# A graph-attention layer in fp32: the first loads reordered, the second unit's projection moved up front, and the last unit's product finished by halves

## The chip, the cores and the metric

One Trainium2 chip, one of its cores. The time is device microseconds of one execution, as the median of three runs. Lower is better.

## The reference, cut to what matters

For each of 8 graphs of 1024 nodes with 256 features, the layer computes

```python
q = x @ Wq.T;  k = x @ Wk.T;  v = x @ Wv.T          # [8, 1024, 256]
rel = adj.T * (q @ k.T)                              # [8, 1024, 1024]
rel = rel / norm(rel, axis=2)                        # each row by its length
out = layernorm(x + rel @ v)                         # over the 256 features
```

`adj` is symmetric, 1024 by 1024, and holds zeros and ones. Everything is float32.

## The kernel before, in words

Queries and keys are never formed. With G = Wq^T Wk, computed once, y = x G (as its transpose) is formed for a half graph, and a tile of scores is x times y. The work is cut into 16 **units**: unit u is half a graph, 512 nodes. It has 2 tiles of **y** (`project_y`), 8 tiles of **scores** (128 nodes by the unit's 512, `scores`), 8 steps of **rel_x** that multiply a masked score tile with x and add it into the two PSUM banks `zt0` and `zt1` (one for each half `d` of the 256 features), and 4 pieces of **finish**, which multiply `zt` with Wv and give 128 rows of the result each.

For precision every operand of a product is split in a high part and a rest, `_hi` and `_lo`: ScalarE copies to `_hi`, VectorE (or GpSimd for x, `xn` and `xt`) subtracts to get `_lo`. A product is then three matmuls, hi*hi, hi*lo and lo*hi, so a tile of y or scores and a step of rel_x are 6 matmuls of 512 columns each. Scores and y share four PSUM banks, the **ring**: a tile may be written when the tile four places ahead of it has been split (`lo_done`).

The order on every engine is written by hand. On VectorE a score tile goes `mask` (times adj), then, after ScalarE's `rel_hi` copy and its square, `rel_split` (the `_lo`); only then comes the next tile's mask. The squares are added on GpSimd (`add_square`), then summed by column (`column_sums`), folded by a small matmul (`norms`) and raised to -0.5 on GpSimd, to give `rnorm`. The previous unit's last two rel_x steps, its norms and its finish stand between the current unit's scores; so does the y of the next unit. VectorE adds x and takes the layernorm's statistics, ScalarE normalises two units later (`normalise`). The first two and the last two units are written out, those between are a loop of four.

SP issues all loads and stores on one queue, in program order. x comes in three forms: transposed into `raw` (for y and scores), by rows into `raw` (to be split for rel_x), and by rows into `xo` (for the residual, overwritten by the result). At the start SP issues Wq, Wk, the two halves of graph 0's xT, adj 0 to 3; then it waits until raw is split and issues x by rows, Wv, and adj 4 to 7. TensorE runs some small matmuls on zeros before and behind G (`keep_warm`, counts `WARM`). After the last unit's rel_x come norms, and four finish pieces in a row.

Of the kernel before, what the change touches and what calls it, by code (L numbers as in the profile page):

```python
# [24 lines left out]
WARM = (6, 7)  # L25
# [5 lines left out]
assert PEEL + BODY * TRIPS == UNITS - 2  # L31

# [43 lines left out]
def build(nc, x, xT, adj, wq, wk, wvT, out):  # L76
    ctx = ExitStack()
    with ctx:
# [24 lines left out]
        wq_sb = sb("wq_sb", [P, KT, D])  # L103
        wk_sb = sb("wk_sb", [P, KT, D])
# [3 lines left out]
        fold_raw = sb("fold_raw", [P, P])  # L108
# [74 lines left out]
        def unit_rows(t, u):  # L183
            return t[bass.ds(u * HALF, HALF), :].rearrange("(t p) d -> p t d", p=P)
# [3 lines left out]
        xT_rows = xT.rearrange("b d n -> (b d) n")  # L188
# [22 lines left out]
        def _(sp):  # L211
            def load_xt(c, rows):
                sp.dma_start(raw[c][:, :].rearrange("p (k n) -> p k n", k=KT),
                             rows[:, c * HALF:(c + 1) * HALF].rearrange("(k p) n -> p k n", p=P)
                             ).then_inc(raw_in[c], 16)

            def load_xn(c, r0):
                sp.dma_start(raw[c][:, :].rearrange("p (m d) -> p m d", m=NT),
                             x_rows[bass.ds(r0 + c * HALF, HALF), :].rearrange("(m p) d -> p m d", p=P)
                             ).then_inc(raw_in[c], 16)  # L220
# [7 lines left out]
            def load_adj(m):  # L228
                sp.dma_start(adj_sb[:, m, :], adj[m * P:(m + 1) * P, :]).then_inc(adj_in[m], 16)
# [15 lines left out]
            def next_xt(u, c):  # L245

                if not at(u, UNITS - 2):
                    sp.wait_ge(xn_lo_done, u * 2 + (2 * c + 2))
                    load_xt(c, xT_rows[bass.ds(u * (D // 2) + D, D), :])

            def next_xn(u, c):
                if not at(u, LAST):
                    sp.wait_ge(xt_lo_done, u * 2 + 2 * c)
                    load_xn(c, u * HALF + HALF)

            def unit(u, k):
# [16 lines left out]
            for n in range(NT):  # L273
# [4 lines left out]
                r0 = LAST * HALF + n * P  # L278
                sp.dma_start(out_rows[r0:r0 + P, :], xo[1][:, n, :]).then_inc(stored[1], 16)
# [4 lines left out]
        def _(pe):  # L284
# [603 lines left out]
```

## Time and profile before

| | |
|---|---|
| median of three runs | 471.87 us (469.08 to 472.05) |
| the profiled execution's own time | 473.93 us |
| its span, first to last instruction | 472.2 us |
| TensorE matmul busy | 454.1 us, 96% |
| weight loads / VectorE / ScalarE / GpSimd busy | 81% / 62% / 50% / 54% |
| TensorE clock granted, mean | 0.983 |
| first matmul of y | at 11.08 us |
| a unit of the loop | 27.53 us |
| last normalise of the last unit | starts at 468.63 us |

The profile's page gives busy shares over the whole span. Here they say that TensorE is the bound of nearly all of it. The timeline and the stretches, shown further below, say where it is not.

### The profile page before, as it was taken

The page shows a single profiled execution, that of the slowest core. Times are in us where ns is not written, and L with a number is a line of the kernel's source. Part 1 is how long each engine was busy: PE and PEld are TensorE (multiplying, and loading weights), DVE is VectorE, ACT ScalarE, POOL GpSimd, SP SyncE. Part 2 cuts the span into 40 slices and gives each one's busy share as a digit, 9 for nine tenths or more (in the row PEclk, how much of TensorE's full clock was granted, in tenths as well). Part 3 has the DMA queues.
Part 4 walks back from the last instruction along what each step waited for, and adds up shares of the span by engine and source line. Part 5 has one row for each costly group of instructions (what it writes and reads, how often), then busy time and mean ns, then how long its engine had stood idle before and what let it go on. Part 6 is the DMA issues. An engine that isn't in the chain of part 4 may idle for free.

```text
span 472.2 us, 7259 instructions
## 1 busy us (share of the span) xinstructions
PE 454.1 (96%) x2162; PEld 382.3 (81%) x2162; DVE 290.7 (62%) x635; ACT 237.1 (50%) x450; POOL 255.0 (54%) x221
## 2 busy tenths in 40 slices
PE   6889999999999999999999999999999999999974
PEld 5668888888888888888888888888888888887854
DVE  2355666657666665666666576666656666665654
ACT  3453445555465545546455554655455464554540
POOL 2085564756557455665547565574556655464442
PEclk9889999999999999999999999999999999999996
DMA  7924011412123140330313121231403303020201
GB/s 254 346 90 133 2 46 43 136 45 80 56 70 109 47 133 0 119 103 21 112 44 133 44 82 51 67 110 44 133 0 126 96 28 107 1 91 0 90 29 60
DMA packets 31731, 38.77 MB, mean 82 GB/s; under 512 B 1248, under 2 KB 26592, under 8 KB 31712
## 3 DMA queue, kind: packets, MB, share of 16 engines
q1 hardware_dynamic: 31712, 38.54, 24.9%
q8 instruction: 9, 0.15, 0.1%
q14 instruction: 10, 0.08, 0.1%
HBM read 30.15 MB, written 8.39 MB: 82 GB/s over the span
## 4 chain that ended last, share of the span: by engine, by line
PE 88%; DVE 3%; ACT 3%; issue 2%; DMA 2%; POOL 1%; SPq 0%; POOLq 0%; DVEq 0%
PE ring L286 44%; PE zt L286 35%; PE fin L286 9%; DMA raw<-xT 2%; DVE ring L675 1%; ACT rel_hi L440 1%; POOL sqsum L603 1%; ACT sq L491 1%; DVE xo L731 1%; ACT xo L505 0%; DVE zt_lo L659 0%; DVE rel_lo L659 0%; DVE stats L736 0%; DVE xt_lo L659 0%; POOL xn_lo L618 0%
## 5 line engine op out<-in xcount | busy, mean ns | idle before, releaser
L603 POOL TENSOR_TENSOR sqsum<-sqsum,sq 128x512 f32<-128x512 f32 x112 | 145.0, 1295 | 170.9 <-ACT sq L491 170.9
L440 ACT ACTIVATE rel_hi<-ring 128x512 fp32r<-128x512 f32 x128 | 76.6, 598 | 210.4 <-DVE ring L675 210.4
L659 DVE TENSOR_TENSOR rel_lo<-ring,rel_hi 128x512 fp32r<-128x512 f32 x128 | 88.5, 691 | 122.8 <-ACT sq L491 117.0
L286 PE MATMUL zt<-rel_hi,xn_hi 128*128 128x512 f32 x256 | 101.4, 396 | 2.8 <-POOL xn_lo L618 1.8
L286 PE MATMUL ring<-y_hi,xt_hi 128*128 128x512 f32 x256 | 100.4, 392 | 1.4 <-DVE y_lo L659 1.4
L286 PE MATMUL zt<-rel_hi,xn_lo 128*128 128x512 f32 x256 | 100.3, 392 | 0.0
L286 PE MATMUL zt<-rel_lo,xn_hi 128*128 128x512 f32 x256 | 100.3, 392 | 0.0
L286 PE MATMUL ring<-y_lo,xt_hi 128*128 128x512 f32 x256 | 100.2, 392 | 0.0
L286 PE MATMUL ring<-y_hi,xt_lo 128*128 128x512 f32 x256 | 99.8, 390 | 0.0
L675 DVE TENSOR_TENSOR ring<-ring,adj_sb 128x512 f32<-128x512 f32 x128 | 88.0, 688 | 14.0 <-PE ring L286 13.3
L491 ACT ACTIVATE sq<-ring 128x512 f32<-128x512 f32 x112 | 66.6, 595 | 0.0
L286 PEld LDWEIGHTS zt<-rel_hi,xn_hi 128*128 128x128 f32 x256 | 48.2, 188 | 13.6 <-issue 3.4
L286 PEld LDWEIGHTS ring<-y_hi,xt_hi 128*128 128x128 f32 x256 | 48.5, 189 | 11.3 <-DVE y_lo L659 2.1
L286 PEld LDWEIGHTS zt<-rel_hi,xn_lo 128*128 128x128 f32 x256 | 48.3, 189 | 10.2
L286 PEld LDWEIGHTS ring<-y_hi,xt_lo 128*128 128x128 f32 x256 | 48.2, 188 | 10.3
L286 PEld LDWEIGHTS zt<-rel_lo,xn_hi 128*128 128x128 f32 x256 | 48.2, 188 | 9.5
L286 PEld LDWEIGHTS ring<-y_lo,xt_hi 128*128 128x128 f32 x256 | 48.3, 189 | 8.9
L286 PE MATMUL fin<-wv_hl,zt_hi 128*128 128x256 f32 x256 | 49.2, 290 | 3.2 <-DVE zt_lo L659 3.2
L286 PEld LDWEIGHTS fin<-wv_hl,zt_hi 128*128 128x128 f32 x256 | 43.5, 199 | 5.8 <-DVE zt_lo L659 3.3
L731 DVE SCALAR_TENSOR_TENSOR xo<-fin,rnorm,xo 128x256 f32<-128x256 f32 x64 | 28.6, 469 | 22.0 <-POOL rnorm L590 11.6
L618 POOL TENSOR_TENSOR xn_lo<-raw,xn_hi 128x512 fp32r<-128x512 f32 x32 | 41.7, 1306 | 0.0
L505 ACT ACTIVATE xo<-xo,shift,rstd 128x256 f32<-128x256 f32 x62 | 32.1, 595 | 10.3 <-DVE shift L758 8.1
(54 smaller groups left out, 477.3 us busy)
## 6 DMA issues: line engine op xcount, KB each, us to landing
raw<-xT SPq DMA_DIRECT2D x16, 512.0 KB, 3.9
raw<-x SPq DMA_DIRECT2D x16, 512.0 KB, 3.5
xo<-x SPq DMA_DIRECT2D x16, 512.0 KB, 3.5
out<-xo SPq DMA_DIRECT2D x15, 512.0 KB, 3.0
adj_sb<-adj SPq DMA_DIRECT2D x8, 512.0 KB, 9.1
out<-xo SPq DMA_DIRECT2D x4, 128.0 KB, 2.1
wq_sb<-wq SPq DMA_DIRECT2D x1, 256.0 KB, 2.9
wk_sb<-wk SPq DMA_DIRECT2D x1, 256.0 KB, 3.1
```

The source lines that it names most:

```text
L286: return nc.tensor.matmul(o, l, r, start=start, stop=stop)
L440: return nc.scalar.activation(dst, src, ACT.Copy)
L491: nc.scalar.activation(dst[:, :], ring[s_bank(u, k, j)][:, :], ACT.Square).then_inc(squared, 1)
L505: nc.scalar.activation(t, t, ACT.Identity, bias=shift[kw % 2][:, n:n + 1], scale=rstd[kw % 2][:, n:n + 1]).then_inc(normalised, 1)
L603: nc.gpsimd.tensor_tensor(sqsum[h][:, :], sqsum[h][:, :], sq[(ADDS * h + j - 1) % 2][:, :], ALU.add).then_inc(added, 1)
L618: nc.gpsimd.tensor_tensor(xn_piece(xn_lo, i), raw_xn(i), xn_piece(xn_hi, i).bitcast(F32), ALU.subtract).then_inc(xn_lo_done, 1)
L659: return nc.vector.tensor_tensor(dst, src, hi.bitcast(F32), ALU.subtract)
L675: nc.vector.tensor_tensor(t, t, adj_sb[:, j, (k % 2) * HALF:(k % 2 + 1) * HALF], ALU.mult).then_inc(masked, 1)
L731: nc.vector.scalar_tensor_tensor(t, fin_of(n), rnorm[h][:, n:n + 1], t, ALU.mult, ALU.add).then_inc(x_added, 1)
```

## The change

Five things are done.

1. **Layout and order of the first loads.** The host lays out Wq and Wk as one array, Wv, adj and xT so that each partition reads one run (4 KB; 2 KB for Wv). The nodes of a half graph are permuted for this: row 4p+t of the half is partition p, place t; adj's rows and columns are permuted alike, and x, residual and stores are addressed as `(p t)` in place of `(t p)`. SP issues Wq and Wk in one DMA, then the two halves of xT, then waits until the first half has landed, and issues adj 0, x of unit 0 into `xo`, adj 1, adj 2, x of unit 1, adj 3, Wv (a buffer of its own) and adj 4 to 7.
2. **x of graph 0 is split from the residual's buffers** `xo`, so the two loads by rows into `raw` and the wait ahead of them go. ScalarE and GpSimd split the first two pieces ahead of unit 0's work.
3. **y of units 0 and 1 up front**: 4 tiles in a row ahead of unit 0's scores. Unit 0 then has no y between its scores. The first tile of each pair waits for its pieces one at a time, and ScalarE and VectorE handle the first piece of xT ahead of G's split. 4 small matmuls stand behind G in place of 7.
4. **The last unit by halves**: its last two score tiles are neighbours; rel_x of tiles 3 to 7 is done for `zt0` mostly ahead of `zt1`; finish runs as eight half pieces, into the ring's banks, those of `zt0` first. On VectorE the other tiles' statistics are woven between the adds.
5. In the last unit `norms` of the unit before stands behind rel_x 0, and `shift_of`, which releases the previous unit's four normalise steps on ScalarE, stands ahead of the last `rel_split` and no longer behind the column sums.

The diff, cut:

```diff
-WARM = (6, 7)
+WARM = (6, 4)
+def s_place(u, j):
+    if at(u, 0):
+        return KT + j
+    return j if at(u, LAST) else S_PLACE[j]
 def s_order(u, j):
-    return u * TILES + KT + (j if at(u, LAST) else S_PLACE[j])
+    return u * TILES + (KT + s_place(u, j))
 def y_order(w, e):
-    return e if at(w, 0) else w * TILES + (KT - TILES + Y_PLACE[e])
+    return w * KT + e if before(w, 2) else w * TILES + (KT - TILES + Y_PLACE[e])
...
         def unit_rows(t, u):
-            return t[bass.ds(u * HALF, HALF), :].rearrange("(t p) d -> p t d", p=P)
+            return t[bass.ds(u * HALF, HALF), :].rearrange("(p t) d -> p t d", p=P)
...
-            sp.dma_start(wq_sb[:, :, :], wq.rearrange("(k p) d -> p k d", p=P)).then_inc(wqk_in, 16)
-            sp.dma_start(wk_sb[:, :, :], wk.rearrange("(k p) d -> p k d", p=P)).then_inc(wqk_in, 16)
+            sp.dma_start(wqk_sb[:, :, :, :], wqk[:, :, :, :]).then_inc(wqk_in, 16)
             for c in range(2):
-                load_xt(c, xT[0])
-            for m in range(4):
-                load_adj(m)
-            sp.wait_ge(xt0_lo_done, 2)
-            load_xn(0, 0)
-            sp.wait_ge(xt0_lo_done, 4)
-            load_xn(1, 0)
-            sp.dma_start(wv_raw, wvT.rearrange("(k p) d -> p k d", p=P)).then_inc(wv_in, 16)
+                load_xt(c, 0)
+
+            sp.wait_ge(raw_in[0], 16)
+            load_adj(0)
+            load_x(0, 0)
+            load_adj(1)
+            load_adj(2)
+            load_x(1, 1)
+            load_adj(3)
+            sp.dma_start(wv_raw[:, :, :], wvT[:, :, :]).then_inc(wv_in, 16)
             for m in range(4, MT):
                 load_adj(m)
...
                 for d in range(KT):
+                    first = before(w, 2) and e == 0
+                    if first:
+                        if at(w, 0) and d == 0:
+                            pe.wait_ge(g_hi_done, 1)
+                        pe.wait_ge(xt_hi_done, 2 * w + d + 1)
                     mm(o, g_hi[:, d, e_], xh[:, d, n_], d == 0, False)
+                    if first:
+                        pe.wait_ge(xt0_lo_done, 2 * w + d + 1)
                     mm(o, g_hi[:, d, e_], xl[:, d, n_], False, False)
+                    if first and at(w, 0) and d == 0:
+                        pe.wait_ge(g_lo_done, 1)
                     last = mm(o, g_lo[:, d, e_], xh[:, d, n_], False, d == KT - 1)
...
-                if has_p:
+                if has_p and not at(u, LAST):
                     norms(p)
                 rel_x(u, k, 0)
+                if at(u, LAST):
+                    norms(p)
...
-            project_y(0, 0, 0)
-            project_y(0, 0, 1)
+            for w in range(2):
+                for e in range(KT):
+                    project_y(w, w, e)
             run_units(pe, unit)
-            rel_x(LAST, LAST % BODY, 6)
-            rel_x(LAST, LAST % BODY, 7)
-            norms(LAST)
-            for n in range(NT):
-                finish(LAST, n)
+            u, k = LAST, LAST % BODY
+            for m in (3, 4, 5, 6):
+                rel_x(u, k, m, (0,))
+            rel_x(u, k, 3, (1,))
+            rel_x(u, k, 7, (0,))
+            for m in (4, 5, 6):
+                rel_x(u, k, m, (1,))
+            norms(u)
+            rel_x(u, k, 7, (1,))
+            pe.wait_ge(zt_lo_done, u * KT + 1)
+            for n in range(3):
+                project(u, n, 0)
+            pe.wait_ge(zt_lo_done, u * KT + 2)
+            project(u, 0, 1)
+            project(u, 1, 1)
+            project(u, 3, 0)
+            project(u, 2, 1)
+            project(u, 3, 1)
...
                 mask(u, k, 7)
+                if at(u, LAST):
+                    shift_of(u - 1, kp)
                 rel_split(u, k, 7)
...
             column_sums(w, kw)
-            shift_of(UNITS - 2, 0)
             column_hi(w)
             column_lo(w)
-            for d in range(KT):
-                zt_split(w, d)
+            zt_split(w, 0)
             wait_norm(w)
             keep_own(w)
             norm_squares(w)
+            zt_split(w, 1)
             for n in (0, 2):
                 add_x(w, kw, n)
+                tile_stats(w, kw, n)
                 add_x(w, kw, n + 1)
-                tile_stats(w, kw, n)
                 tile_stats(w, kw, n + 1)
```

How it moves instructions, at three places. ScalarE's queue from the start to the second score tile, before (`g_hi` is G's copy, `xt_hi` the pieces of xT, `y_hi` the y tiles, `xn_hi` x by rows, `rel_hi` and `sqsum` the first score tile):

```order
L440 ACTIVATE g_hi<-fin 128x512
L440 ACTIVATE xt_hi<-raw 128x512 x4
L440 ACTIVATE fold<-fold_raw 128x128
L440 ACTIVATE y_hi<-ring 128x512 x2
L440 ACTIVATE rel_hi<-ring 128x512
L491 ACTIVATE sqsum<-ring 128x512
L440 ACTIVATE xn_hi<-raw 128x512 x2
```

The same place in the changed kernel:

```order
L477 ACTIVATE xt_hi<-raw 128x512
L477 ACTIVATE g_hi<-fin 128x512
L477 ACTIVATE xt_hi<-raw 128x512 x3
L477 ACTIVATE fold<-sqsum 128x128
L477 ACTIVATE y_hi<-ring 128x512 x4
L477 ACTIVATE xn_hi<-xo 128x512 x2
L477 ACTIVATE rel_hi<-ring 128x512
L534 ACTIVATE sqsum<-ring 128x512
```

One piece of xT stands ahead of G's copy, and four y tiles and two pieces of x stand ahead of the first score tile.

VectorE's queue in unit 0 of the changed kernel, from the y tiles to the mask of unit 1's first tile (L720 is the mask, L703 the splits, `wv_hl` Wv's):

```order
L703 TENSOR_TENSOR y_lo<-ring,y_hi 128x512 x4
L720 TENSOR_TENSOR ring<-ring,adj_sb 128x512
L703 TENSOR_TENSOR rel_lo<-ring,rel_hi 128x512
...
L703 TENSOR_TENSOR rel_lo<-ring,rel_hi 128x512
L703 TENSOR_TENSOR wv_hl<-wv_raw,wv_hl 128x2x256
L720 TENSOR_TENSOR ring<-ring,adj_sb 128x512
L703 TENSOR_TENSOR rel_lo<-ring,rel_hi 128x512
```

Before, one y_lo stood behind the third rel_lo and one behind the sixth. Now unit 0 is eight pairs of mask and split with Wv's split behind the fourth.

VectorE's queue at the end of the last unit, before:

```order
L675 TENSOR_TENSOR ring<-ring,adj_sb 128x512
L659 TENSOR_TENSOR rel_lo<-ring,rel_hi 128x512
L696 TENSOR_REDUCE colsum<-sqsum 128x16
L752 SCALAR_TENSOR_TENSOR shift<-meanvar,rstd 128x4
L703 CAST colsum_hl<-colsum 128x16
L659 TENSOR_TENSOR colsum_hl<-colsum,colsum_hl 128x16
L659 TENSOR_TENSOR zt_lo<-zt,zt_hi 128x512 x2
L713 COPY_PREDICATED own_sum<-own_quad,fin 128x32
```

and in the changed kernel:

```order
L720 TENSOR_TENSOR ring<-ring,adj_sb 128x512
L797 SCALAR_TENSOR_TENSOR shift<-meanvar,rstd 128x4
L703 TENSOR_TENSOR rel_lo<-ring,rel_hi 128x512
L741 TENSOR_REDUCE colsum<-sqsum 128x16
L748 CAST colsum_hl<-colsum 128x16
L703 TENSOR_TENSOR colsum_hl<-colsum,colsum_hl 128x16
L703 TENSOR_TENSOR zt_lo<-zt,zt_hi 128x512
L758 COPY_PREDICATED own_sum<-own_quad,fin 128x32
L764 TENSOR_REDUCE normsq<-own_sum 128x4
L703 TENSOR_TENSOR zt_lo<-zt,zt_hi 128x512
```

The shift has moved ahead of the last rel_lo, and the second zt_lo behind the norm.

## Rows read from the trace of the kernel before

**Rows 1.** Page, busy us (share) xcount; DMA issues: xcount, KB each, us to landing.

```profile
PE 454.1 (96%) x2162; PEld 382.3 (81%) x2162; DVE 290.7 (62%) x635; ACT 237.1 (50%) x450; POOL 255.0 (54%) x221
...
raw<-xT SPq DMA_DIRECT2D x16, 512.0 KB, 3.9
raw<-x SPq DMA_DIRECT2D x16, 512.0 KB, 3.5
```

**Rows 2.** Stretch of one unit: length; PE, PEld, DVE, ACT, POOL busy (x); clock, DMA, GB/s.

```profile
42.60:70.13 27.53, 27.53 (x134) 23.24 (x134) 16.72 (x38) 12.20 (x23) 13.26 (x12) 1.00 0.19 59
```

**Rows 3.** Timeline, start: start us, us, engine line op out<-in xcount [idle before <-releaser].

```profile
4.38 2.56 PE L286 MATMUL fin<-wk_sb,wq_sb 128*128 128x256 f32 x8
...
6.98 0.60 ACT L440 ACTIVATE g_hi<-fin 128x512 fp32r<-128x512 f32 x1 [4.90 <-PE fin L286]
...
8.98 1.15 ACT L440 ACTIVATE xt_hi<-raw 128x512 fp32r<-128x512 f32 x2 [1.41 <-DMA raw<-xT]
9.64 2.60 DVE L659 TENSOR_TENSOR xt_lo<-raw,xt_hi 128x512 fp32r<-128x512 f32 x4 [1.34 <-ACT xt_hi L440]
...
11.08 0.48 PE L286 MATMUL ring<-xt_hi,g_hi 128*128 128x512 f32 x1 [2.58 <-DVE xt_lo L659]
...
16.85 0.50 PE L286 MATMUL ring<-y_hi,xt_hi 128*128 128x512 f32 x1 [1.41 <-DVE y_lo L659]
```

**Rows 4.** Timeline of unit 1: first score tile, its mask, the second zt_lo, rel_x 0.

```profile
42.44 0.39 PE L286 MATMUL ring<-y_hi,xt_hi 128*128 128x512 f32 x1
...
44.00 0.70 DVE L675 TENSOR_TENSOR ring<-ring,adj_sb 128x512 f32<-128x512 f32 x1 [1.40 <-PE ring L286]
...
50.93 0.68 DVE L659 TENSOR_TENSOR zt_lo<-zt,zt_hi 128x512 fp32r<-128x512 f32 x1
...
51.98 0.48 PE L286 MATMUL zt<-rel_hi,xn_hi 128*128 128x512 f32 x1
```

**Rows 5.** Timeline of unit 0.

```profile
18.64 0.70 DVE L675 TENSOR_TENSOR ring<-ring,adj_sb 128x512 f32<-128x512 f32 x1 [1.83 <-PE ring L286]
...
21.16 0.69 DVE L675 TENSOR_TENSOR ring<-ring,adj_sb 128x512 f32<-128x512 f32 x1
...
25.77 0.54 PE L286 MATMUL zt<-rel_hi,xn_hi 128*128 128x512 f32 x1 [1.84 <-POOL xn_lo L618]
...
29.32 1.20 DVE L659 TENSOR_TENSOR wv_hl<-xo,wv_hl 128x512 fp32r<-128x512 f32 x1
```

**Rows 6.** Stretches of 1 us, columns as in rows 2.

```profile
3.00:4.00 1.00, 1.00 (x6) 1.00 (x6) 0.00 (x0) 0.00 (x0) 0.70 (x3) 1.00 0.83 290
4.00:5.00 1.00, 1.00 (x5) 0.68 (x4) 0.00 (x0) 0.00 (x0) 0.66 (x3) 1.00 0.47 121
...
14.00:15.00 1.00, 1.00 (x4) 0.62 (x2) 0.24 (x1) 0.00 (x0) 0.00 (x0) 0.50 0.99 318
...
27.00:28.00 1.00, 1.00 (x4) 0.81 (x3) 0.49 (x1) 0.48 (x1) 1.00 (x1) 0.50 0.00 0
```

**Rows 7.** Timeline of the last unit.

```profile
437.22 0.47 PE L286 MATMUL zt<-rel_hi,xn_hi 128*128 128x512 f32 x1 [0.98 <-DVE zt_lo L659]
...
451.72 0.69 DVE L659 TENSOR_TENSOR rel_lo<-ring,rel_hi 128x512 fp32r<-128x512 f32 x1 [1.16 <-ACT sq L491]
...
452.95 1.02 POOL L595 TENSOR_TENSOR rstd<-var_eps,minus_half 128x4 f32<-128x4 f32 x1
...
454.24 0.69 DVE L659 TENSOR_TENSOR rel_lo<-ring,rel_hi 128x512 fp32r<-128x512 f32 x1 [1.22 <-ACT sq L491]
...
456.34 2.07 ACT L505 ACTIVATE xo<-xo,shift,rstd 128x256 f32<-128x256 f32 x4 [2.20 <-DVE shift L752]
...
460.27 0.79 PE L286 MATMUL fin<-wv_hl,zt_hi 128*128 128x256 f32 x2 [3.19 <-DVE zt_lo L659]
...
463.23 0.88 DVE L731 SCALAR_TENSOR_TENSOR xo<-fin,rnorm,xo 128x256 f32<-128x256 f32 x2 [2.70 <-PE fin L286]
...
468.63 0.73 DVE L765 TENSOR_SCALAR xo<-xo,meanvar,rstd 128x256 f32<-128x256 f32 x2 [0.81 <-POOL rstd L595]
```

More of the change, by code:

```diff
@@ L344, in scores, with rel_x @@
                 last.then_inc(tile_full, 1)
-            def rel_x(w, kw, m):
+            def rel_x(w, kw, m, ds=range(KT)):
                 h = kw % 2
@@ L362, in rel_x @@
                         last.then_inc(z_full, 1)
-                if m in (1, 3, 5):
+                if m in (1, 3, 5) and not at(w, LAST):
                     last.then_inc(xn_used, 1)
@@ L384, in finish, with project @@
                     pe.wait_ge(own_kept, w + 1)
+                for d in range(KT):
+                    project(w, n, d)
+            def project(w, n, d):
                 n_ = slice(n * P, (n + 1) * P)
-                o = fin_of(n)
-                for d in range(KT):
-                    mm(o, zt_hi[:, d, n_], wv_hl[:, d, 0, :], d == 0, False)
-                    mm(o, zt_hi[:, d, n_], wv_hl[:, d, 1, :], False, False)
-                    last = mm(o, zt_lo[:, d, n_], wv_hl[:, d, 0, :], False, d == KT - 1)
-                last.then_inc(fin_full, 1)
+                o = fin_of(w, n)
+                mm(o, zt_hi[:, d, n_], wv_hl[:, d, 0, :], d == 0, False)
+                mm(o, zt_hi[:, d, n_], wv_hl[:, d, 1, :], False, False)
+                last = mm(o, zt_lo[:, d, n_], wv_hl[:, d, 0, :], False, d == KT - 1)
+                if d == KT - 1:
+                    last.then_inc(fin_full, 1)
             def unit(u, k):
@@ L422, in unit @@
                 scores(u, k, 6)
+                if at(u, LAST):
+                    scores(u, k, 7)
+                    return
                 rel_x(u, k, 3)
@@ L553, in unit @@
                 square(u, k, 7)
-            for e in range(KT):
-                split_y(0, 0, e)
+            for w in range(2):
+                for e in range(KT):
+                    split_y(w, w, e)
+            for i in range(2):
+                split_xn(0, 0, i)
             run_units(act, unit)
@@ L649, in unit @@
                 add_square(u, k, 7)
+            for i in range(2):
+                split_xn(0, 0, i)
             run_units(pool, unit)
@@ L770, in unit @@
                 w, kw = u + 1, (k + 1) % BODY
-                has_p, has_q, has_w = not at(u, 0), not before(u, 2), not at(u, LAST)
+                has_p, has_q, has_w = not at(u, 0), not before(u, 2), not (at(u, 0) or at(u, LAST))
                 mask(u, k, 0)
@@ L835, in unit @@
                 mask(u, k, 7)
+                if at(u, LAST):
+                    shift_of(u - 1, kp)
                 rel_split(u, k, 7)
-            for e in range(KT):
-                y_split(0, 0, e)
+            for w in range(2):
+                for e in range(KT):
+                    y_split(w, w, e)
             dve.wait_ge(zeros_done, 2)
@@ L845, in _ @@
             column_sums(w, kw)
-            shift_of(UNITS - 2, 0)
             column_hi(w)
             column_lo(w)
-            for d in range(KT):
-                zt_split(w, d)
+            zt_split(w, 0)
             wait_norm(w)
```

152 lines of the change are left out of this document (76 added, 76 removed).

## The prediction

> **What bounds the kernel now.** I read the page's busy shares first: TensorE is busy 96% of the span [rows 1]. Then the stretch of one unit: 27.53 us long, 27.53 us of matmul, clock 1.00 [rows 2]. So the loop has no hole and nothing off TensorE can shorten it. It is 18 tiles of six 512-column matmuls (8 scores, 8 rel_x, 2 y) and the finish; six matmuls take 1.36 us (six starts 0.227 apart), 24.5 in all, which leaves 3.0 for finish and norm. What can be won lies ahead of the loop and behind it. The timelines of both ends show it.
>
> Start: the first y starts at 11.08 because xT lands late (ScalarE waited 1.41 for it, to 8.98) [rows 3]. Unit 1's scores start at 42.44 [rows 4]; up to there 18 tiles, 24.5 us, are done, so 42.44 - 11.08 - 24.5 = 6.9 us are lost behind the first y: waits of 1.41 [rows 3] and 1.84 [rows 5], and two stretches of about 3 us at half the clock, 1.2 GHz: 12.3 to 15.3 and 26.1 to 29.1, two of their slices in [rows 6]. Each costs about 1.5.
>
> End: rel_x ends at about 456.6 (12 tiles and the finish, 16.3 and 2.9, behind the 437.22 of [rows 7]), but the first Wv matmul starts at 460.27, since ScalarE was held by four normalise steps from 456.34 until 458.4 [rows 7] before it could copy `zt`. Then 24 Wv matmuls, the adds from 463.23, and the last normalise at 468.63 [rows 7].
>
> **The start, step by step.** G's matmuls started at 4.38 as the second weight load landed. One DMA of the same bytes in its place I leave at 4.38: g done at 6.94, as 6.98 for its copy shows [rows 3].
>
> First half of xT (call its landing R). Ahead of it in the queue are 512 KB of weights, before as now. Adj no longer follows it before it has landed. Between 3 and 4 us the queue moved 290 GB/s, between 4 and 5 only 121 [rows 6]. Had it kept 290 from 2 us on, the 1.05 MB would be there at 5.6; before it was there at 8.96. These are the bounds. I take 6.8, nearer the lower, since nothing is queued with it but the second half of xT.
>
> Row size weighed against the trace: 512 KB of xT in 2 KB rows took 3.9 us to land and x in 1 KB rows 3.5 [rows 1], so in the loop shorter rows were no slower. The Trainium skill (DMA: Bandwidth & Descriptors, Specifications) asks for only 512 B or more for line rate; by it 4 KB rows buy nothing, here or in the loop, and the trace agrees for the loop. I charge nothing to row size in the loop. If row size was not what made 121 GB/s either, R stays near 8.96: that is a rival below.
>
> With R = 6.8: ScalarE's piece 0 (0.6) to 7.45, G's copy (0.60) to 8.05, piece 1 to 8.6 by the durations of [rows 3]. VectorE at 0.65 each: xt_lo 0 to 8.15, g_lo to 8.8, xt_lo 1 to 9.5. TensorE's y starts at 8.1, waits for g_lo and for xt_lo 1, and ends its fifth matmul's wait at 9.55. Two matmuls and three tiles later, 0.45 + 4.08, unit 0's scores start: **S = 14.1**. The second half of xT needs to be split by then only for the third tile (at 11.4): pieces 2 and 3 end at 10.1 and 10.8, so it is hidden.
>
> Unit 0 has no y now: 14 tiles, 19.0 us. x by rows is split ahead (ScalarE twice 0.6 behind the y copies, GpSimd twice 1.3), done at S + 3.8, needed at S + 5.4: the 1.84 wait [rows 5] goes. The cover of the loads: adj 0 is issued at R and has half of xT ahead of it; at only 290 GB/s [rows 6] 512 KB take 1.8, so it lands at 10.4, x at 12.2, adj 1 at 14.0, adj 2 at 15.8, x of unit 1 at 17.6, adj 3 at 19.4. The masks want adj at 15.6, 18.1, 20.6 and 23.1, ScalarE x at 14.7 and 19.9: over 2 us to spare everywhere. Without that cover each us of lateness would move the whole kernel by one.
>
> **What is late next**: VectorE's chain. A tile's mask, ScalarE's copy and square, and the rest come every 2.52 us (18.64 to 21.16) [rows 5]; the chain cannot overlap tiles. Before, y tiles between the scores gave it time; now eight tiles follow in a row, with Wv's split, 1.1 us beside GpSimd [rows 5]. Masks stand at S + 1.45, then 4.0, 6.5, 9.0, 12.7, 15.2, 17.7, 20.2; unit 1's first mask at S + 22.7, though its tile is full at S + 20.4. TensorE itself loses 0.2 at rel_x 5. In unit 1, rel_x 0 needs zt_lo; from the mask (44.00) to that rel_x takes 7.7 at the least: 50.93 + 0.68 + 0.1 [rows 4]. The last unit, which has no y to fill the time, waits there already, 0.98 [rows 7]. So it may start at S + 22.7 + 7.75 = S + 30.45, and TensorE arrives at S + 19.04 + 0.2 + 9.54 = S + 28.8: **a new wait of 1.65**, 1.85 with the 0.2. Bounds: 0.6 (Wv's split hidden) and 3.0.
>
> **The clock.** Drops followed the idle stretches of 2.58 and 1.84, none followed 0.98 [rows 3, 5, 7] (the 1.41 ended as a slow stretch did and shows nothing). My 1.65 is nearest to 1.84, so I count one drop: 3 us at half speed [rows 6], + 1.5. The Trainium skill (TensorE: Matmul & The Clock Gate, Part 1) says that how many matmuls run cold varies from run to run of one kernel. If the gate does not close here, the sum is 1.5 less. In the first y the waits are some 0.5 and 0.5, far under 1.84, and I count none.
>
> Unit 2 starts, before, at 42.44 + 27.53 = 69.97. After: 14.1 + 19.04 + 27.53 + 1.85 + 1.5 = 64.0. **Gain 5.95.**
>
> **The loop**: 14 units' matmuls are the same. 0.
>
> **The end, in times of before.** Up to the end of rel_x 2, 447.05 (456.58 less 7 tiles), nothing moves: norms and shift stand elsewhere, hidden. (The wait of 0.98 stays: rel_x 0 waits for zt_lo as before.) Two score tiles to 449.77; three half steps of 0.68 to 451.8; the fourth needs rel_lo 6, done at 452.4; then to 453.85; `zt0`'s last half step needs rel_lo 7 (454.24 + 0.69), so it ends at 455.9. This order adds waits of 0.7 and 1.2, and rel_x of `zt1` ends at 458.65, 1.9 later than before. The shift now follows rstd (452.95 + 1.02) at once, so ScalarE's four normalise steps run 454.2 to 456.3 (2.07) [rows 7]; `zt0` is copied by 456.8, its zt_lo there at 457.5; `zt1` by 459.3, zt_lo at 460.0. Nine half-piece matmuls of `zt0` fill the wait; three more and the first piece is full at 460.6. rnorm: norms at 457.8, 1.8 of VectorE and GpSimd, 459.6, hidden. The adds start at 460.65 for 463.23: **gain 2.6**. From the add to the last normalise it was 5.4 (463.23 to 468.63) and is VectorE's own chain, so it stays; even with a cold clock the third piece is full before its add. Bounds 1.2 (half the waits grow) and 3.2 (no rel_lo wait).
>
> **Sum.** 5.95 + 0 + 2.6 = 8.55. The profiled execution's own time is 473.93, so 465.4. The median of the runs shown is 471.87, 2.06 lower; against it: **463.3 us**.
>
> **Rivals.**
> A. The clock does not drop at the new wait, because it is shorter than 1.84 or by phase: 463.3 - 1.5 = **461.8**. For it: my wait is between 0.98 and 1.84. Against: an error of 0.2 decides.
> B. xT lands as late as before, R = 8.96: ScalarE and VectorE start 2.15 later, S = 16.2, **465.4**. For it: the slow second of 121 GB/s came before adj could matter much; against: adj's four issues lay in the queue from 2.8 on.
> C. Both rel_lo waits at the end grow and `zt1`'s matmuls go cold: gain there 1.2, and a second cold stretch in the first y: 463.3 + 1.4 + 1.5 = **466.2**.
> D. Slower than before: the loop loses its cover. From zt_lo's end (51.61) to rel_x 0 (51.98) there are only 0.37 us of room per unit [rows 4]. If loads and stores in 4 KB runs stretch ScalarE's and VectorE's 7.7 us chain, every unit waits. It decides above 0.37 us, and it must exceed that by 8.55 / 14 = 0.6, so 1.0 us or 13% on the chain, to eat the gain; at 1.4 us: 463.3 + 14 x 1.03 = **477.7**. Against it: adj's 4 KB rows were landing from 13 us on (the DMA engines 0.99 busy at 14 to 15 [rows 6]), and VectorE's masks behind that took 0.70 and 0.69, the one at 44.00 0.70 [rows 4, 5].
> That the change does not do what it says is excluded by the order of its instructions.
>
> **Chances.** Forecast 0.38, A 0.30, B 0.17, C 0.11, D 0.04. The range: the runs shown spread by 2.8 below their median, so A with the lower bound of the new wait gives 458.5; B with one more drop gives 467. **458.5 to 467.** A measurement of this kernel tells about 1% (4.7 us) from no change. Faster by over 1%, below 467.2: 0.9 (the forecast, A, B, and half of C). Within 1%: 0.07. Slower: 0.03.
>
> **What would show it.** Right: xT's first copy on ScalarE near 6.8, first y near 8.1, unit 0's scores near 14.1, no wait for xn_lo, one wait of 1 to 2.5 us on DVE zt_lo in unit 1 with the clock at 0.5 behind it, stretches of a unit at 27.53, four normalise steps ahead of the zt copies at the end, first add 4.4 to 5 us before the last store is issued. Wrong: a y that starts past 10; any wait of TensorE on adj; unit stretches above 27.6; zt copies still behind the normalise by over 1 us; a drop of the clock in the first y.

## The result, and the profile after

The changed kernel takes 464.80 us, the median of four runs (463.88 to 464.91). The kernel before took 470.48 beside it (four runs, 468.95 to 472.05). The ratio is 0.9875, with an interval of 0.9829 to 0.992: 5.7 us less. The forecast was 463.3, in a range of 458.5 to 467. The profiled execution's own time is 464.72, its span 463.0; against 473.93 and 472.2 that is 9.2 us less in both. Why the two profiles differ by more than the medians is explained below.

The page of the kernel after, busy shares and two of its DMA issues, beside [rows 1]:

```profile
PE 449.6 (97%) x2156; PEld 377.7 (82%) x2156; DVE 291.0 (63%) x635; ACT 237.2 (51%) x450; POOL 255.1 (55%) x221
...
raw<-xT SPq DMA_DIRECT2D x16, 512.0 KB, 3.3
raw<-x SPq DMA_DIRECT2D x14, 512.0 KB, 3.2
```

TensorE has 6 small matmuls fewer, and its busy time fell by 4.5 us. That is mostly the clock: a slow microsecond of [rows 6] is as fully busy as a fast one, but shows 4 matmuls, where one at full speed in *end_only* below shows 6. The timeline of the start (start, length, engine, line, operation; in brackets the idle time before and what ended it), beside [rows 3]:

```profile
4.33 3.36 PE L294 MATMUL fin<-wqk_sb 128*128 128x256 f32 x8
...
5.56 0.63 ACT L477 ACTIVATE xt_hi<-raw 128x512 fp32r<-128x512 f32 x1 [3.49 <-DMA raw<-xT]
...
7.73 0.60 ACT L477 ACTIVATE g_hi<-fin 128x512 fp32r<-128x512 f32 x1 [1.54 <-PE fin L294]
...
8.38 0.50 PE L294 MATMUL ring<-xt_hi,g_hi 128*128 128x512 f32 x1
```

xT is split from 5.56 on (8.98 before), and the first y starts at 8.38 for 11.08. But look at what ScalarE waits for at 7.73: for G. The first piece of xT had been there for two microseconds and copied for 1.5. Later on, unit 0's first score, TensorE's waits up to unit 2, unit 2's first score, and the stretch in which the second of them is paid, beside [rows 4]:

```profile
14.37 0.39 PE L294 MATMUL ring<-y_hi,xt_hi 128*128 128x512 f32 x1
...
32.42 0.50 PE L294 MATMUL zt<-rel_hi,xn_hi 128*128 128x512 f32 x1 [0.21 <-DVE rel_lo L703]
...
44.96 0.47 PE L294 MATMUL zt<-rel_hi,xn_hi 128*128 128x512 f32 x1 [1.34 <-DVE zt_lo L703]
...
62.95 0.39 PE L294 MATMUL ring<-y_hi,xt_hi 128*128 128x512 f32 x1
```

The loop, by stretches (window, its length, busy time and count of PE, PEld, DVE, ACT and POOL, granted clock, DMA share, GB/s), beside [rows 2]; and above it the two microseconds with the new wait:

```profile
44.00:46.00 2.00, 1.04 (x5) 0.89 (x6) 1.37 (x3) 1.58 (x3) 0.58 (x1) 1.00 0.00 0
```
```profile
60.50:88.00 27.50, 27.50 (x135) 23.21 (x134) 17.54 (x39) 15.18 (x31) 17.29 (x14) 1.00 0.22 77
```

Every microsecond of a unit is a matmul, as before. The clock behind the new wait is 1.00: no drop followed it. The last unit, beside [rows 7]:

```profile
430.20 0.47 PE L294 MATMUL zt<-rel_hi,xn_hi 128*128 128x512 f32 x1 [1.00 <-DVE zt_lo L703]
...
445.46 0.50 PE L294 MATMUL zt<-rel_hi,xn_hi 128*128 128x512 f32 x1 [0.40 <-DVE rel_lo L703]
...
447.18 2.08 ACT L548 ACTIVATE xo<-xo,shift,rstd 128x256 f32<-128x256 f32 x4
...
447.98 0.50 PE L294 MATMUL zt<-rel_hi,xn_hi 128*128 128x512 f32 x1 [0.87 <-DVE rel_lo L703]
...
449.16 0.58 ACT L477 ACTIVATE zt_hi<-zt 128x512 fp32r<-128x512 f32 x1
...
451.65 0.39 PE L294 MATMUL ring<-wv_hl,zt_hi 128*128 128x256 f32 x2
...
453.22 0.50 PE L294 MATMUL ring<-wv_hl,zt_hi 128*128 128x256 f32 x2 [0.35 <-DVE zt_lo L703]
...
453.88 0.48 DVE L776 SCALAR_TENSOR_TENSOR xo<-ring,rnorm,xo 128x256 f32<-128x256 f32 x1 [0.71 <-PE ring L294]
...
459.15 0.73 DVE L810 TENSOR_SCALAR xo<-xo,meanvar,rstd 128x256 f32<-128x256 f32 x2 [0.81 <-POOL rstd L639]
```

**Where the 9.2 us of the profiles came from.** rel_x 0 of the last unit starts at 430.20 for 437.22, so 7.0 were won ahead of it. The loop gave nothing: from rel_x 0 of unit 1 to that of the last unit it takes 385.24 us before (51.98 to 437.22) and after (44.96 to 430.20). From there to the last normalise it is 28.95 for 31.41, so 2.5 at the end. The stores behind it take 3.85 for 3.57, but 3.59 in a second profile of the changed kernel, so these 0.3 are not the change's. Of the 7.0, 2.70 is the earlier first y. How much of the other 4.3 is clock is measured by the run *end_only* below.

### The profile page after: what moved, and what is told of

Read it like the earlier page. It is cut to its first block, busy times and chain, and to the rows that moved or that the text cites. A ratio compares the mean times of both kernels' runs of the same rounds, so it can differ in the third digit from the quotient of the medians.

```text
span 463.0 us, 7234 instructions
## 1 busy us (share of the span) xinstructions
PE 449.6 (97%) x2156; PEld 377.7 (82%) x2156; DVE 291.0 (63%) x635; ACT 237.2 (51%) x450; POOL 255.1 (55%) x221
## 4 chain that ended last, share of the span: by engine, by line
PE 86%; DVE 5%; ACT 4%; issue 2%; POOL 1%; POOLq 0%; DVEq 0%
PE ring L294 43%; PE zt L294 34%; PE fin L294 9%; DVE ring L720 2%; ACT rel_hi L477 2%; ACT sq L534 1%; DVE rel_lo L703 1%; POOL sqsum L647 1%; DVE xo L776 1%; DVE zt_lo L703 1%; DVE stats L781 0%; POOL rstd L639 0%; ACT zt_hi L477 0%; DVE wv_hl L703 0%; ACT sqsum L534 0%
## 5 line engine op out<-in xcount | busy, mean ns | idle before, releaser
L703 DVE TENSOR_TENSOR rel_lo<-ring,rel_hi 128x512 fp32r<-128x512 f32 x128 | 88.6, 692 | 121.2 <-ACT sq L534 115.7
L720 DVE TENSOR_TENSOR ring<-ring,adj_sb 128x512 f32<-128x512 f32 x128 | 88.1, 688 | 10.2 <-PE ring L294 9.7
L294 PE MATMUL fin<-wv_hl,zt_hi 128*128 128x256 f32 x240 | 44.2, 282 | 0.0
L294 PEld LDWEIGHTS fin<-wv_hl,zt_hi 128*128 128x128 f32 x240 | 39.1, 190 | 2.5
L776 DVE SCALAR_TENSOR_TENSOR xo<-fin,rnorm,xo 128x256 f32<-128x256 f32 x60 | 27.0, 470 | 18.8 <-POOL rnorm L634 11.6
L662 POOL TENSOR_TENSOR xn_lo<-raw,xn_hi 128x512 fp32r<-128x512 f32 x28 | 36.3, 1295 | 0.0
L654 POOL TENSOR_TENSOR xt_lo<-raw,xt_hi 128x512 fp32r<-128x512 f32 x28 | 36.3, 1295 | 0.0
```

The costliest lines, as they stand in the source:

```text
L294: return nc.tensor.matmul(o, l, r, start=start, stop=stop)
L654: nc.gpsimd.tensor_tensor(xt_piece(xt_lo[nb], i), raw_xt(i), xt_piece(xt_hi[nb], i).bitcast(F32), ALU.subtract).then_inc(xt_lo_done, 1)
L662: nc.gpsimd.tensor_tensor(xn_piece(xn_lo, i), raw_xn(u, i), xn_piece(xn_hi, i).bitcast(F32), ALU.subtract).then_inc(xn_lo_done, 1)
L703: return nc.vector.tensor_tensor(dst, src, hi.bitcast(F32), ALU.subtract)
L720: nc.vector.tensor_tensor(t, t, adj_sb[:, j, (k % 2) * HALF:(k % 2 + 1) * HALF], ALU.mult).then_inc(masked, 1)
L776: nc.vector.scalar_tensor_tensor(t, fin_of(w, n), rnorm[h][:, n:n + 1], t, ALU.mult, ALU.add).then_inc(x_added, 1)
```

## The experiments

All times are medians, and ratios are to the kernel before, measured beside each: it took 469.69 beside *start_only*, *end_only*, *adj_at_once* and *short_rows*, 472.21 beside *wv_moved*, *both_moved*, *y1_in_unit0* and *x_split_late*, and 469.88 beside *weights_short*, *shift_only*, *after_again* and *best*.

**The start alone.** The last unit's order on TensorE, VectorE and in `norms` and `shift_of` is that of before.

```diff
-            for m in (3, 4, 5, 6):
-                rel_x(u, k, m, (0,))
...
+            rel_x(LAST, LAST % BODY, 6)
+            rel_x(LAST, LAST % BODY, 7)
+            norms(LAST)
+            for n in range(NT):
+                finish(LAST, n)
```

> The changed kernel with the end of the kernel before (rel_x tile by tile, finish in four whole pieces, shift behind the column sums). Theory 'the two ends are independent and add': the changed kernel's whole gain at the start stands, 7.0 us of span (unit 2 starts near 62.95 instead of 69.97), the end costs what it cost before: span 472.2 - 7.0 = 465.2, own time about 466.9. Rival 'the end absorbs the start', since the last unit's VectorE chain is the limit there: less than 5 us of gain would be left.

465.78 us (465.42 to 466.14), ratio 0.9913 (0.9881 to 0.9946). TensorE waits 3.19 again ahead of the Wv matmuls, and they run cold, as this stretch and its clock of 0.50 show:

```profile
454.00:456.00 2.00, 2.00 (x11) 2.00 (x11) 0.55 (x2) 0.00 (x0) 0.18 (x1) 0.50 0.00 0
```

So the start brings most of it. The profile's own time is 465.98, where 466.9 was expected. From rel_x 0 of the last unit to the last normalise it takes 30.54, for 31.41 in before with the same instructions: the slow stretch ends at about 456.7 here, ahead of the last four Wv matmuls, and in before behind all of them.

**The end alone**: before's loads, layout and first units, the last unit of the change.

```diff
-            project_y(0, 0, 0)
...
+            for m in (3, 4, 5, 6):
+                rel_x(u, k, m, (0,))
```

> The kernel before with the changed end alone. Theory 'they add': 2.2 us less span than before, 470.0, with the first add at 460.9 and the last normalise at 466.2 in times of before. Rival 'the end's order only pays with the rest': within 1 us of before.

469.0 us (467.41 to 470.7), 0.9973 (0.9944 to 1.0002): by the medians no gain clear of the noise, where 2.2 us were expected, though its last unit takes 28.96 from rel_x 0 to the last normalise, as the changed kernel's. The surprise is in the start, which has before's instructions and before's waits, 1.93, 1.41 and 1.84, and no slow stretch at all. TensorE's row and the stretch behind it, beside the 25.77 of [rows 5] and the 27:28 of [rows 6] at a clock of 0.50:

```profile
24.36 0.47 PE L288 MATMUL zt<-rel_hi,xn_hi 128*128 128x512 f32 x1 [1.84 <-POOL xn_lo L642]
```
```profile
26.00:27.00 1.00, 1.00 (x6) 0.81 (x6) 0.08 (x1) 0.89 (x2) 0.72 (x1) 1.00 0.40 39
```

From the first y to rel_x 0 of the last unit it takes 423.19 (11.01 to 434.20), and in before's profile 426.14 (11.08 to 437.22): **two clock drops cost 2.95 us.** The run *shift_only* below, again with before's start, has one of the two and takes 424.77 (10.73 to 435.50): none, one and two drops are 1.58 and 1.37 apart. The same instructions may have them or not. All runs of before for which a clock is recorded fall in three groups by time and mean clock: 468.5 to 470.3 us at 0.990 to 0.992, 471.5 to 472.7 mostly at 0.986 to 0.988, and 473.4 to 474.6 at 0.983 or 0.984. The profiled one, 473.93 at 0.983, is of the third. That these are none, one and two drops at the start fits, but was seen only where there is a profile.

**Adj not held back.** The four first adj loads are issued right behind xT.

```diff
-            sp.wait_ge(raw_in[0], 16)
-            load_adj(0)
-            load_x(0, 0)
-            load_adj(1)
...
+            for m in range(4):
+                load_adj(m)
+            load_x(0, 0)
+            load_x(1, 1)
```

> The changed kernel, but SP issues adj 0 to 3 right behind xT without waiting for its first half, then x of units 0 and 1, Wv, adj 4 to 7; rows of 4 KB stay. Theory 'order': adj in the queue slowed xT, so xT's first piece is split near 8 to 9 again instead of 5.6, y starts near 10 and the time is 1.5 to 2.5 us longer than the changed kernel's. Rival 'row length': xT lands within 0.5 us of 5.6 and, since G is done only at 7.7, the time does not change.

464.37 us (463.97 to 464.55), 0.9882 (0.985 to 0.9914). Piece 0 of xT is split at 5.99, later than the change's 5.56 but near the 5.91 of its second profile, and still 3.0 earlier than before. The queue carried 426 GB/s between 4 and 5 us where [rows 6] have 121:

```profile
5.99 0.63 ACT L474 ACTIVATE xt_hi<-raw 128x512 fp32r<-128x512 f32 x1 [3.92 <-DMA raw<-xT]
```
```profile
4.00:5.00 1.00, 0.71 (x4) 0.41 (x3) 0.00 (x0) 0.00 (x0) 0.68 (x3) 1.00 1.05 426
```

With the weights in one load of 4 KB rows, adj queued right behind xT thus costs nothing that stands out of the spread, as the expectation's rival had it.

**Short rows in the new order**: weights in two loads of 1 KB rows, xT in 2 KB rows.

```diff
-            sp.dma_start(wqk_sb[:, :, :, :], wqk[:, :, :, :]).then_inc(wqk_in, 16)
+            for q in range(2):
+                sp.dma_start(wqk_sb[:, q, :, :], wqk[q, :, :, :].rearrange("k p d -> p k d")).then_inc(wqk_in, 16)
...
+                             xT_rows[bass.ds(r0 * KT + c * D, D), :].rearrange("(k p) n -> p k n", p=P)
```

> The changed kernel with its order of issue, but Wq and Wk in two loads of 1 KB rows and all of xT in 2 KB rows, as before. Theory 'order': xT's first piece is split within 0.5 us of 5.6 and the time stays within 0.3 us. Rival 'row length': it is split between 7 and 9, as before (8.98), y starts 0 to 2 us later. A third: both count, each gives a part of the 3.4 us.

465.38 us (465.12 to 465.76), 0.9909 (0.9877 to 0.9941). Piece 0 comes at 7.71, between the change's and the 8.63 to 8.98 of the three profiles with before's start. So the expectation's third case holds, both count. The slow microsecond is back:

```profile
4.00:5.00 1.00, 0.98 (x4) 0.65 (x3) 0.00 (x0) 0.00 (x0) 0.68 (x3) 1.00 0.49 143
```

**Only the weights in short rows**; the first half of the diff above, xT in 4 KB rows.

> The changed kernel with Wq and Wk in two loads of 1 KB rows, xT in 4 KB rows. Theory 'what is ahead in the queue counts, so the 1 KB rows delay xT': its first piece is split near 7.0 to 7.7, as with all rows short (7.71). Rival 'xT's own 2 KB rows made it late': near 5.6. In both cases the time stays within 0.5 us of 464.6, since G is done only after 7.

465.19 us (464.43 to 465.56), 0.9884 (0.9839 to 0.9929), 0.8 more than the changed kernel beside it, where under 0.5 was expected. Piece 0 is as late as with all rows short:

```profile
4.00:5.00 1.00, 0.99 (x6) 0.64 (x5) 0.00 (x0) 0.00 (x0) 0.65 (x3) 1.00 0.54 165
```
```profile
4.46 1.99 PE L295 MATMUL fin<-wqk_sb 128*128 128x256 f32 x8
...
7.78 0.63 ACT L478 ACTIVATE xt_hi<-raw 128x512 fp32r<-128x512 f32 x1 [5.70 <-DMA raw<-xT]
...
8.95 0.50 PE L295 MATMUL ring<-xt_hi,g_hi 128*128 128x512 f32 x1 [1.60 <-ACT g_hi L478]
```

So xT's own rows do nothing; the form of the **weights** ahead of it in the queue does, 2.2 us. The weights themselves are there as early as ever: G starts at 4.46, and at 4.33 to 4.74 with one load. It is xT behind them that is late. The second load's issue puts xT's issue 0.56 later, which may be part of it. One load of 1 KB rows wasn't tried, so whether two loads or short rows make the rest stays open. The bound of the first y, at 8.95, is xT here: G is done at 6.45, but its copy on ScalarE stands behind the late piece of xT. It is only 0.6 later than the change's, since there G, done at 7.69, was the bound.

**Wv's rest moved** on VectorE, from behind `rel_lo` 3 to between the mask and the rest of tile 4, where VectorE waits for ScalarE's square.

```diff
                 mask(u, k, 4)
                 if has_p:
                     tile_stats(p, kp, 0)
+                if at(u, 0):
+                    dve.wait_ge(wv_hi_done, 1)
+                    to_lo(wv_hl[:, :, 1, :], wv_raw[:, :, :], wv_hl[:, :, 0, :]).then_inc(wv_lo_done, 1)
```

> The changed kernel with Wv's split moved on VectorE from behind rel_lo 3 to between mask 4 and rel_lo 4, where VectorE waits 1.22 us for ScalarE. Theory 'the new wait in unit 1 comes from VectorE's chain, which Wv's split makes 1.1 us longer': the waits of TensorE at rel_x 5 of unit 0 (0.4) and at rel_x 0 of unit 1 (1.5) fall to 0 and 0.4, unit 2 starts 1.5 us earlier, and the time is 1.5 us less than the changed kernel's (463.1). Rival 'TensorE waits for the zt copies on ScalarE': the wait stays.

463.31 us (462.11 to 463.56), 0.981 (0.9745 to 0.9875). The wait at rel_x 5 is gone, that in unit 1 is 0.73 for 1.34 (0.4 was expected):

```profile
44.02 0.47 PE L294 MATMUL zt<-rel_hi,xn_hi 128*128 128x512 f32 x1 [0.73 <-DVE zt_lo L703]
```

Wv's rest itself took 0.68 here, and 1.20 in [rows 5]. GpSimd is at work beside it in both places. In the changed kernel VectorE starts it 0.64 into an addition of GpSimd's, and takes longer; here VectorE starts 0.02 ahead of GpSimd's own split, and it is GpSimd that takes 1.81 in place of 1.29. First the changed kernel, then this one:

```profile
25.48 1.29 POOL L647 TENSOR_TENSOR sqsum<-sqsum,sq 128x512 f32<-128x512 f32 x1 [1.23 <-ACT sq L534]
26.12 1.21 DVE L703 TENSOR_TENSOR wv_hl<-wv_raw,wv_hl 128x512 fp32r<-128x512 f32 x1
```
```profile
26.91 0.68 DVE L703 TENSOR_TENSOR wv_hl<-wv_raw,wv_hl 128x512 fp32r<-128x512 f32 x1
26.93 1.81 POOL L662 TENSOR_TENSOR xn_lo<-xo,xn_hi 128x512 fp32r<-128x512 f32 x1
```

**And `zt_lo` first**: besides, in every unit VectorE splits `zt0` ahead of `rel_lo` 1.

```diff
-                rel_split(u, k, 1)
                 if has_p:
                     zt_split(p, 0)
+                rel_split(u, k, 1)
                 mask(u, k, 2)
```

> As the kernel with Wv's split moved, and in every unit the first zt_lo moved from behind rel_lo 1 to ahead of it (between mask 1 and rel_lo 1, where VectorE waits 1.6 us). Theory 'chain': 0.6 us less from mask 0 to rel_x 0 in every unit; in the loop it is hidden, in unit 1 the last 0.4 us of waiting go, in the last unit the wait of 1.0 becomes 0.4: 1.0 us less than with Wv's split alone, 462.1. Rival 'zt_hi is copied too late on ScalarE, so zt_lo then holds up rel_lo 1': no gain, or a loss in every unit of the loop.

461.71 us (461.32 to 462.2), 0.9788 (0.9724 to 0.9852). The wait in unit 1 shrinks to 0.17, that of the last unit to 0.44:

```profile
42.37 0.47 PE L294 MATMUL zt<-rel_hi,xn_hi 128*128 128x512 f32 x1 [0.17 <-DVE zt_lo L703]
...
427.04 0.47 PE L294 MATMUL zt<-rel_hi,xn_hi 128*128 128x512 f32 x1 [0.44 <-DVE zt_lo L703]
```

From the first y to rel_x 0 of the last unit it takes 419.57 (7.47 to 427.04), for 421.82 in the change: the two moves are worth 2.25 there. The late chain of VectorE is thus what the new wait was made of.

**y of unit 1 back in unit 0.**

```diff
-            for w in range(2):
+            for w in range(1):
                 for e in range(KT):
                     project_y(w, w, e)
```

> The changed kernel with the y of unit 1 back between the scores of unit 0. Theory 'y up front trades one wait for another': TensorE again waits 1.4 us for y_lo ahead of the first score, and the waits of 0.4 and 1.5 us in units 0 and 1 go; unit 2 starts within 0.6 us of 62.95, and the time is within 0.8 us of the changed kernel's 464.6. Rival 'y up front is what brought the gain at the start': unit 2 starts 2 us or more later.

464.88 us (463.96 to 465.36), 0.9849 (0.9783 to 0.9914). The 1.41 of before is back, and the wait in unit 1 is half as long:

```profile
13.06 0.50 PE L292 MATMUL ring<-y_hi,xt_hi 128*128 128x512 f32 x1 [1.41 <-DVE y_lo L701]
...
45.32 0.47 PE L292 MATMUL zt<-rel_hi,xn_hi 128*128 128x512 f32 x1 [0.67 <-DVE zt_lo L701]
```

From the first y to rel_x 0 of the last unit it takes 422.33 (8.22 to 430.55), the change 421.82 (8.38 to 430.20). So y up front brought 0.5 us: it trades one wait for others, as the theory said.

**x of graph 0 split late**: the first two pieces still from `xo`, but at their old places in unit 0.

```diff
-            for i in range(2):
-                split_xn(0, 0, i)
             run_units(act, unit)
...
                 square(u, k, 0)
+                if at(u, 0):
+                    split_xn(u, k, 0)
```

> The changed kernel, with the first two pieces of x split at their old places in unit 0 (ScalarE behind the first square, GpSimd behind the first add) but still from the residual's buffers. Theory 'this split ahead took away a wait': TensorE waits 3.2 us for xn_lo at rel_x 0 of unit 0 (near 23 instead of 19.8); 1.9 of it comes back, as the waits for VectorE's chain in units 0 and 1 go, so unit 2 starts 1.4 us later, 2.9 with a clock drop behind the wait. Rival 'hidden': no change.

466.87 us (466.43 to 467.8), 0.9895 (0.983 to 0.9961). The wait is now 3.19, and a cold stretch follows:

```profile
22.68 0.47 PE L294 MATMUL zt<-rel_hi,xn_hi 128*128 128x512 f32 x1 [3.19 <-POOL xn_lo L662]
```
```profile
24.00:25.00 1.00, 1.00 (x3) 0.72 (x3) 0.00 (x0) 1.00 (x3) 1.00 (x1) 0.50 0.05 21
```

From the first y (7.85) to rel_x 0 of the last unit (432.77) it takes 424.92, 3.1 more than in the change. So this part of the change brings the most at the start, the clock drop it spares included. By the medians it is 2.1 to 2.5 us.

**Only `shift_of` moved**, on the kernel before.

```diff
-            shift_of(UNITS - 2, 0)
...
                 mask(u, k, 7)
+                if at(u, LAST):
+                    shift_of(u - 1, kp)
                 rel_split(u, k, 7)
```

> The kernel before with one edit: in the last unit the shift that releases ScalarE's four normalise steps stands ahead of the last rel_lo. Theory 'most of the gain at the end is this one move': the zt copies start at 456.8 and not 458.3 (in times of before, less what the clock gives), the last normalise 1.5 us earlier; from rel_x's last matmul to the first add 4.9 us in place of 6.5. Rival 'the order by halves makes it': less than 0.5 us.

466.74 us (465.88 to 469.27), 0.9932 (0.9907 to 0.9957). The Wv matmuls wait 1.06 for 3.19 and run at full clock:

```profile
435.50 0.47 PE L286 MATMUL zt<-rel_hi,xn_hi 128*128 128x512 f32 x1 [0.98 <-DVE zt_lo L659]
...
456.43 0.51 PE L286 MATMUL fin<-wv_hl,zt_hi 128*128 128x256 f32 x2 [1.06 <-DVE zt_lo L659]
...
458.17 0.88 DVE L731 SCALAR_TENSOR_TENSOR xo<-fin,rnorm,xo 128x256 f32<-128x256 f32 x2 [1.47 <-PE fin L286]
...
462.92 0.73 DVE L765 TENSOR_SCALAR xo<-xo,meanvar,rstd 128x256 f32<-128x256 f32 x2 [0.81 <-POOL rstd L595]
```
```profile
456.00:458.00 2.00, 1.57 (x13) 1.57 (x14) 0.66 (x3) 0.00 (x0) 1.02 (x1) 1.00 0.54 181
```

From rel_x 0 to the last normalise: **27.42**, for 31.41 before and 28.95 in the change. This one line is worth 4.0 there: the Wv matmuls start 2.1 earlier (20.93 behind rel_x 0 for 23.05), and the other 1.9 come behind that, where they run at full clock and not at half. The rest of the change at the end takes 1.5 of it back. The medians say the same: this run is 3.1 us under the kernel before, *end_only* 0.7. Its own start had again one slow stretch, from 11.4 to 14.8 us, and none behind the 1.84 at 25.66.

**The changed kernel again**, beside the last one.

> The changed kernel itself, for a second profile and a comparison on the same chip: 464.6 us. If the time of G's eight matmuls (3.36 in the first profile, 2.2 to 3.5 in the others) is a matter of the clock at the start and not of the kernel, it will differ here by up to 1 us with all instructions the same. If it belongs to the kernel it will be 3.36 again.

464.36 us (463.57 to 465.05), 0.9868 (0.9833 to 0.9902): the first result holds. rel_x 0 of the last unit at 430.75, last normalise at 459.71: 28.96. G took 3.47, close to the first 3.36. That it is still no matter of the kernel is shown by *both_moved*, which has the same instructions up to there:

```profile
4.56 2.23 PE L294 MATMUL fin<-wqk_sb 128*128 128x256 f32 x8
```

**Both moves and two stores in place of four** at the end, each of two pieces in 2 KB rows.

```diff
+                sp.dma_start(unit_rows(out_rows, LAST)[:, n:n + 2, :], xo[1][:, n:n + 2, :]).then_inc(stored[1], 16)
```

> As the kernel with both moves on VectorE, and the last unit's result stored in two DMAs of two row blocks each (2 KB rows) in place of four of one (1 KB rows). Theory 'the four issues, 0.6 us each, stand behind one another on SP at the end': 0.5 us less than with both moves alone, 461.2, and under the changed kernel by 3.4 us or 0.7%. Rival 'the landing of the last bytes sets the end': a larger last store lands later and nothing is won.

461.95 us (461.17 to 462.95), 0.9817 (0.9782 to 0.9852). It is 2.4 us faster than the changed kernel beside it, and no two runs of the two overlap; 3.4 was expected. The two moves on VectorE account for it (2.25 above). The stores brought nothing: from the last normalise (457.12) to the end of the span (461.0) it is 3.9 us, in the two profiles of the change 3.85 and 3.59.

## Why the prediction was right, and where it was not

By the profiles, the gain and its two places were forecast well: 9.2 us for 8.55, nothing in the loop, 7.0 for 5.95 at the start, 2.5 for 2.6 at the end. By the medians the gain is 5.7 us. Several steps missed, and their errors partly cancel. Step by step:

- **R, the landing of xT: the step that failed.** It was put at 6.8, for the reason that nothing is queued behind xT; the form of the loads ahead of it got no term. It was 5.56, just under the lower bound of 5.6. From 8.98 the new order with short rows brings it to 7.71 (1.3 us by order, 0.9 from the earliest profile with before's start), and the weights in one load of 4 KB rows to 5.56 (2.15). With the long rows the order adds nothing clear (*adj_at_once*). So the order's term was too large and the term left out was the larger one. Row size was weighed by [rows 1], transfers in a quiet loop, alone; the 121 GB/s of [rows 6] stood there as the sign, and was read as a matter of what comes behind. The Trainium skill (DMA: Bandwidth & Descriptors, Specifications) asks for 512 B or more for line rate; with two loads of 1 KB rows these runs moved 143 and 165 GB/s in that microsecond, and 426 and 430 with one load of 4 KB rows, so here the measurement decides against charging nothing, though it doesn't part the rows from the number of loads. In the loop, too, the longer rows landed 0.6 and 0.3 us sooner, at no gain.
- **G's term failed too, the other way.** g was to be done at 6.94, but its eight matmuls took 3.36, to 7.69, for 2.56 in [rows 3]. The two errors cancel: the first y came at 8.38 for 8.1, and **S** at 14.37 for 14.1. That this time comes out right is luck and doesn't show its working right; here the first piece of xT had 1.5 us to spare. Rival B, xT as late as before, did not come: in the nine profiles with one load of weights its first piece is split at 5.56 to 5.99. At 7.78 it made the first y 0.6 later.
- **The 1.84 wait for xn_lo** is gone, and the cover of adj held: TensorE waited on no adj. *x_split_late* confirms the cause: with the split back at its old place TensorE waits for xn_lo, 3.19 us in this kernel.
- **VectorE's chain** gave the new wait where it was named: 0.21 at rel_x 5 for 0.2, and 1.34 for 1.65 (1.49, counted against a row of matmuls without a gap). *wv_moved* and *both_moved* confirm the cause.
- **The clock drop at the new wait did not come; rival A came true there** (44:46 at 1.00). None of the six profiles with a wait of 1.33 or 1.34 there has a slow stretch behind it. One case of 1.84 was too little to go by: 1.84 had a drop in before's profile and none in *end_only* and *shift_only*. From the first y on, all waits of TensorE of 2.58 or longer were followed by a slow stretch (2.58, 2.76, and three of 3.19), and of the shorter ones (up to 1.93) only that one of 1.84; no wait lies between 1.93 and 2.58. The Trainium skill (TensorE: Matmul & The Clock Gate, Part 1) says, of a kernel's start, that the number of cold matmuls varies from run to run of one kernel; here two, one and no slow stretch in three profiles with the same start (before, *shift_only*, *end_only*) agree in kind. The two stretches of before were put at 3 us each; they run from 12.4 to 15.8 and from 26.0 to 29.4, and the price of some 1.5 each holds.
- **Unit 2** started at 62.95 for 64.0, so the gain was 7.0 for 5.95. The 1.05 more is the 1.5 of the drop that did not come, less 0.27 at S and some 0.2 in small gaps.
- **The end** is right in size, 2.46 for 2.6, with the waits 0.40 and 0.87 for 0.7 and 1.2. But two parts were costed as one, and one of them costs. *shift_only* has 4.0. Against it, the halves start Wv's matmuls of `zt0` 0.5 later (21.45 behind rel_x 0 for 20.93) and those of `zt1` at 23.02, the first add 1.0 later (23.68 for 22.67), and from there to the last normalise it takes 5.27 for 4.75, with the statistics woven between the adds. No run parts these two. It was written down that `zt1` is done 1.9 us later; not asked was what the shift alone would do. The 5.4 from the add to the last normalise was called VectorE's own chain, but before's second pair of adds waits 0.54 for TensorE, which runs at half the clock there.
- **From the profile's own time to the median** 2.06 were subtracted. That was wrong for this kernel: its own time, 464.72, stands at its median, 464.80. Before's stood 2.06 above the median shown first and 3.5 above that of the four runs, and its mean clock, 0.983, is that of its slowest group, with two slow stretches at the start and one behind the 3.19 at the end. No profile of the changed kernel has one at its start, so there was nothing to subtract. It is also why the profiles show 9.2 and the medians 5.7: of the 9.2, 2.95 is clock at the start, 4.1 waits and earlier loads, 2.2 the end (with its own cold stretch).
- **The number itself owes something to luck.** By own times the forecast was 465.4 for 464.72. It held a drop of 1.5 that did not come, and was 0.9 too early in the rest (S, small gaps, the end, the stores). Taking off 2.06 then put it 1.5 under the median. The low end of its range, 458.5, doesn't follow from its parts: 461.8 less 1.05 for the shorter wait and 2.8 for the spread is 458.0.

Not tried: the two moves of VectorE with the last unit in before's order and only the shift moved. From the 461.7 to 461.95 measured, less the 1.5 us above, it would take some 460.3, an estimate.

## What to carry to other kernels

Split every part of a change that touches one resource (here: order and row form of the first loads; the shift and the halves) and cost each without the other, since a good total can hold a part that loses. When a late load becomes early, ask at once what ends the wait next; the rest of the gain is not there. And before a profile's gain is read as work saved, count the slow clock stretches in both profiles: three microseconds of this gain were drops that the kernel before has in some executions only.

## What the runs showed of the hardware

- The first microseconds of the queue depend on the form of what is **ahead**: with 512 KB of weights in two loads of 1 KB rows, 121 to 165 GB/s between 4 and 5 us (five profiles); in one load of 4 KB rows, 401 to 430 (nine). The weights land no later for it (G starts at 4.33 to 4.46, for 4.33 to 4.74); what is queued behind them does. In the loop the longer rows shorten a load of xT from 3.9 to 3.3 us to landing and of x from 3.5 to 3.2, where nobody waits for it.
- G's eight matmuls are the same in every kernel, and took from 1.99 us (*weights_short*) to 3.49 (*short_rows*), 3.36 and 3.47 in two profiles of the changed kernel. The granted clock reads 1.00 there in all of them. In the nine profiles with one load of weights it ran from 2.23 to 3.47, and the first y with it, from 7.47 to 8.81.
- Where VectorE and GpSimd both worked from SBUF at once, the one that started second took longer in these profiles: Wv's rest took 1.21 us on VectorE when it started into GpSimd's addition, and 0.68 when it started 0.02 us ahead of GpSimd's split, which then took 1.81 for 1.29 elsewhere.
- One wait, of 1.84 us on the same instruction, was followed by a slow stretch in one of three profiles (before), and not in *end_only* and *shift_only*.
